# Moving the late streams, the substitution and the mean squares in the recurrence of a two-layer macaron kernel

## The chip, the cores and the metric

The kernel runs on one core of a Trainium2 chip. A core has TensorE (PE, matmuls into PSUM), VectorE (DVE), ScalarE (ACT), GpSimd (POOL) and SyncE (SP, which here issues all DMAs). Each works through its own instructions in the order in which they are written; between engines there are only semaphores: an instruction waits until another engine has raised one. The metric is the device time of one execution in microseconds (us), as the median of several runs; lower is better.

## The reference, cut to what matters

Six residual blocks on x (8 x 1024 x 256, float32): a gated FFN, a gated delta network, the FFN again, a channel mixer with token shift, block-local attention, the mixer again.

```python
x = x + 0.5 * ffn(layernorm(x))        # down(silu(gate x) * up x), int weights / 127
x = x + gdn(layernorm(x))              # below
x = x + 0.5 * ffn(layernorm(x))
x = x + 0.5 * mixer(layernorm(x))      # sigmoid(xr W_r) * (relu(xk W_k)^2 W_v)
x = x + attention(layernorm(x))        # 16 heads of 16, rope, causal in blocks of 64
x = x + 0.5 * mixer(layernorm(x))

gdn:    q, k, v = silu(causal conv of x W), q and k normalised; 16 heads, dk 64, dv 128
S = a_t * (S - b_t * k_t (k_t S)) + k_t v_t
o_t = q_t S
out = rms_norm(o) @ Wo.T
```

## The kernel before

The tokens are taken in 16 groups of 512 (8 sequences of two groups). One pass of the loop does the first FFN and the delta network of one group and, mixed into it, the rest of the network (the *tail*) of the group before. It has three stages: the FFN and projections with convolution, which also prepare the triangular systems of the delta network, and the *recurrence*, which this change is about.

**The recurrence** goes over eight chunks c of 64 tokens; each needs the state S of the one before. In chunk c:
- TensorE: `old_state(c)` = keys times S. VectorE: `right_side(c, 0/1)` (line 922). TensorE: `solve(c, 0/1)` with the inverted system. ScalarE copies the result. TensorE: `new_state(c)`; VectorE: `s_update(c, 0/1)` (line 943), which `old_state(c + 1)` waits for (`s_ready`).
- `keys_t(c + 1)` on TensorE and `keys(c + 1)` on VectorE (line 951) prepare the keys.
- The output of chunk c - 1: `from_state` and `output` on TensorE, squares on ScalarE, `mean_square` on VectorE (lines 958, 962, `ms_ready`), a power on GpSimd (line 1243, `fr_ready`, a reciprocal root), `normalise` on VectorE (line 932, `on_ready`). One chunk later TensorE waits for it in `normal_out` and transposes it (`output_t`); only then may `from_state` write the same banks again.
- From c = 5 on, `projected` on TensorE multiplies 128 tokens of outputs with Wo.

**Inverting the systems.** Each 64 x 64 system has two 32 x 32 diagonal cells. SyncE gathers the cells through device memory, GpSimd inverts them by forward substitution, one row after the other (`substitute(first, last)`, lines 1168 and 1171, then `finish_cells`, lines 1175 and 1177), SyncE spills and scatters them back (`d_back`). TensorE forms the rest in `inverse_q` and `inverse_t`, with a copy on ScalarE after each (`qp_ready`, `ti_ready`). The first four chunks' systems are done ahead of the recurrence, the second four within it: their `inverse_q(1, 0)` stands in chunk 3, where TensorE waits for `d_back`.

**The tail.** On every engine the tail is a generator that is advanced at fixed points: `fill(FILL_FIRST)` for ten steps ahead of chunk 0, then three slots in each chunk (`FILL`, lines 40 and 41), so slot n = 3c + 0, 1, 2. The ten steps do the FFN's hidden tiles; the last two gates of half 1 (`g14`, `g15`) and `down(1)` come in slots 0 and 1. Then two streams run, `late(0)` and `late(1)`, one for each half of 256 tokens, with 20 steps each: 0 transposes x (`x0s`), 1 mixer matmuls (`shift`, on VectorE `mix`, line 592), 2 values, 3 transposes again (`x0a`), 4 queries, keys and values of attention, 5 spread, 6 transposed keys (`kt`), 7 to 13 scores, softmax (`soft`, `sums`) and weighted values (`scaled`), 14 and 15 transposed output (`oa0`) and output matrix, 16 to 19 the second mixer. `LATE_AT` (line 42) says in which slot each stream takes which step, for all engines at once. Step 2 of VectorE ends with statistics and normalisation (line 504); the power for it is `rstd` on GpSimd (line 1089), and `masked_keys` (line 1108) and `rotated` (line 1099) of the attention run there as well.

Results of the tail go through three PSUM banks in turn; `tail_ring` lists them in order of use, and an entry may start when the entry three places before has been read.

The queues around the change: VectorE before runs right_side(c), slot 3c, mean_square(c - 1), slot 3c + 1, s_update(c), keys(c + 1), normalise(c - 1), slot 3c + 2. GpSimd runs slot 3c, a half of the substitution's rows (c = 0 and 1), the power of chunk c - 1, slot 3c + 1, the other half, slot 3c + 2.

## Time and profile before

| | |
|---|---|
| median of 3 runs | 7501.48 us (7497.56 to 7509.38) |
| the profiled execution | 7509.38 us, its span 7506.5 us |
| TensorE, matmuls | 6322.8 us busy, 84% of the span |
| VectorE | 4569.2 us, 61% |
| ScalarE | 2621.5 us, 35% |
| GpSimd | 2269.2 us, 30% |
| mean granted clock of TensorE | 0.914 of full speed |
| DMA | 226.37 MB, mean 30 GB/s |

Busy time is what an engine's own instructions take. A wait appears as idle time in front of an instruction, with the line of the semaphore instruction that the engine's queue passed last (`PEq L2026` is TensorE's queue at line 2026, here the wait for `r_ready`). The granted clock is the share of TensorE's full speed (2.4 GHz) that it was given in a stretch; 0.50 is 1.2 GHz. A matmul in float32 shows as two instructions in the timelines, so 16 calls read x32.

### The profile page before, as it was taken

What the parts mean: (1) busy time and instruction counts of PE and PEld (TensorE: products, weight loads), DVE (VectorE), ACT (ScalarE), POOL (GpSimd) and SP (SyncE); (2) the same over time, 40 slices, a digit from 0 to 9 for tenths busy, and PEclk for the clock granted to TensorE, in tenths of its full rate; (3) what the DMA queues carried; (4) which work ended last, traced back from release to release, by engine and by line L of the source; (5) the groups of instructions that cost most, each with busy time, mean ns of one, the idle gap of its engine ahead of it and who ended that gap; (6) DMA issues with size and microseconds to landing.
All of it is one profiled execution on the core that took longest, in us unless ns stands there. A gap on an engine that the chain in (4) does not pass through costs nothing. (4 is left out here: it accounts for less than half of the span.)

```text
span 7506.5 us, 162627 instructions
## 1 busy us (share of the span) xinstructions
PE 6322.8 (84%) x60192; PEld 4597.0 (61%) x60192; DVE 4569.2 (61%) x9685; ACT 2621.5 (35%) x5275; POOL 2269.2 (30%) x3893
## 2 busy tenths in 40 slices
PE   7888888988888888888888888788888888888887
PEld 4665656656576565756657566565656657566575
DVE  6556575665756657566565656657556575655654
ACT  3324242332423325243252433324233252432421
POOL 2513324141331513315033241423315143151421
PEclk9999898989989999899898989899999898999988
DMA  1110001001010101001110110110101010011000
GB/s 53 32 38 22 27 30 38 29 22 40 20 35 29 32 32 31 23 29 32 41 22 23 35 38 29 22 40 21 35 29 32 35 28 23 29 33 41 22 27 5
DMA packets 376536, 226.37 MB, mean 30 GB/s; under 512 B 336896, under 2 KB 353920, under 8 KB 367488
## 3 DMA queue, kind: packets, MB, share of 16 engines
q1 hardware_dynamic: 375680, 215.29, 9.9%
q8 instruction: 496, 8.13, 0.4%
q14 instruction: 360, 2.95, 0.1%
HBM read 156.54 MB, written 58.72 MB: 29 GB/s over the span
## 5 line engine op out<-in xcount | busy, mean ns | idle before, releaser
L1580 PE MATMUL PS<-BIG 64*64 64x128 f32 (+3 forms) x23200 | 1106.2, 261 | 256.1 <-PEq L2026 116.9
L827 DVE SCALAR_TENSOR_TENSOR PS<-BIG,CW,PS 128x512 f32<-128x512 f32 x1536 | 1155.7, 753 | 203.0 <-DVEq L825 124.8
L1580 PEld LDWEIGHTS PS<-BIG 64*64 64x64 f32 (+2 forms) x23200 | 945.1, 139 | 403.7 <-issue 391.7
L1580 PE MATMUL PS<-XT,BIG 128*128 128x512 f32 x2048 | 1049.2, 645 | 49.5 <-PEq L1891 49.5
L1583 PE MATMUL PS<-CST,BIG 128*128 128x128 f32 x3536 | 585.2, 306 | 330.6 <-PEq L1658 83.1
L1583 PEld LDWEIGHTS PS<-CST,BIG 128*128 128x128 f32 x3536 | 436.4, 155 | 453.2 <-issue 436.4
L1243 POOL TENSOR_TENSOR FR<-MS,NHALF 128x8 f32<-128x8 f32 x128 | 209.9, 1640 | 1517.8 <-POOLq L1242 1341.0
L1580 PEld LDWEIGHTS PS<-XT,BIG 128*128 128x128 f32 x2048 | 394.4, 203 | 390.2 <-issue 381.1
L1089 POOL TENSOR_TENSOR RSTD<-VAR,NHALF 128x2 f32<-128x2 f32 x202 | 142.3, 705 | 1599.1 <-POOLq L1088 1592.4
L1580 PE MATMUL PS<-BIG,CST 128*128 128x256 f32 (+1 forms) x1360 | 504.0, 515 | 109.2 <-PEq L1961 98.1
L1171 POOL TENSOR_TENSOR BIG<-BIG 128x30 f32<-128x30 f32 (+14 forms) x960 | 499.7, 520 | 136.4
L1168 POOL TENSOR_TENSOR BIG<-BIG 128x30 f32<-128x30 f32 (+14 forms) x960 | 474.4, 494 | 187.2 <-POOLq L1232 57.5
L1580 PE MATMUL PS<-XT,WG 128*128 128x256 f32 (+1 forms) x1200 | 442.8, 496 | 42.7 <-PEq L1652 20.9
L1580 PE MATMUL PS<-BIG,VO 128*128 128x256 f32 x2080 | 464.3, 380 | 0.9 <-PEq L2211 0.9
L1580 PEld LDWEIGHTS PS<-BIG,CST 128*128 128x128 f32 x1360 | 265.1, 207 | 325.2 <-issue 299.9
L1580 PEld LDWEIGHTS PS<-CST,BIG 64*64 64x64 f32 (+1 forms) x4224 | 325.0, 164 | 193.7 <-issue 191.1
L1580 PEld LDWEIGHTS PS<-BIG,VO 128*128 128x128 f32 x2080 | 395.3, 191 | 61.6 <-issue 9.0
L958 DVE TENSOR_REDUCE MS<-BIG 128x4 f32<-128x512 f32 x256 | 174.2, 685 | 417.4 <-DVEq L957 417.2
L1580 PE MATMUL PS<-XT,WU 128*128 128x256 f32 (+1 forms) x1200 | 409.4, 465 | 0.0
L1415 ACT ACTIVATE BIG<-PS 128x512 f32<-128x512 f32 x512 | 304.2, 594 | 205.9 <-ACTq L1414 205.7
L1580 PE MATMUL PS<-WD,BIG 128*128 128x256 f32 x1584 | 352.5, 381 | 22.1 <-PEq L1626 18.6
L1580 PE MATMUL PS<-CST,BIG 64*64 64x64 f32 (+1 forms) x4224 | 331.1, 234 | 34.8 <-PEq L1858 25.6
(152 smaller groups left out, 10197.6 us busy)
## 6 DMA issues: line engine op xcount, KB each, us to landing
BIG<-in_wv SPq DMA_DIRECT2D x16, 2048.0 KB, 7.4
BIG<-in_wo SPq DMA_DIRECT2D x16, 2048.0 KB, 8.5
BIG<-in_wq SPq DMA_DIRECT2D x16, 1024.0 KB, 4.9
BIG<-in_wk SPq DMA_DIRECT2D x16, 1024.0 KB, 7.6
cells_in<-BIG SPq DMA_DIRECT2D x128, 128.0 KB, 2.7
BIG<-cells_in SPq DMA_DIRECT2D x32, 512.0 KB, 3.7
cells_out<-BIG SPq DMA_DIRECT2D x32, 512.0 KB, 2.6
cells_nat<-BIG SPq DMA_DIRECT2D x32, 512.0 KB, 3.6
```

Source lines behind the costliest of these rows:

```text
L827: op = v.scalar_tensor_tensor(y, pre[:, j:j + G], CW[:, i * TAPS + j:i * TAPS + j + 1], y, ALU.mult, ALU.add)
L958: v.tensor_reduce(MS[:, 4 * x:4 * x + 4], v3(SQO[c][:, 512 * x:512 * x + 512], 4), AX, ALU.add)
L1089: q.tensor_tensor(out=RSTD[:, 2 * k:2 * k + 2], in0=VAR[:, 2 * k:2 * k + 2], in1=NHALF[:, 0:2], op=ALU.pow).then_inc(rstd_ready, 1)
L1168: q.tensor_tensor(out=tmp, in0=each(cells[:, 0:j, j], j, w), in1=over(cells[:, j, j + 1:SUB], j, w), op=ALU.mult)
L1171: q.tensor_tensor(out=cells[:, 0:j, j + 1:SUB], in0=cells[:, 0:j, j + 1:SUB], in1=tmp, op=ALU.add)
L1243: q.tensor_tensor(out=FR[:, :], in0=MS[:, :], in1=NHALF[:, :], op=ALU.pow).then_inc(fr_ready, 1)
L1415: a.activation(TH[:, (i % 2) * G:(i % 2) * G + G], conv_bank(i), ACT.Tanh, scale=0.5).then_inc(cth_ready, 1)
L1580: return nc.tensor.matmul(out_, l, r, start=start, stop=stop)
L1583: return nc.tensor.matmul(out_, in_, ident, is_transpose=True, start=True, stop=True)
```

## The change

Six edits, all of order. No operation is added or dropped, and no size changes.

1. `LATE_AT`: stream 0 takes its steps 0, 1, 2 in slots 1, 2, 3 instead of 0, 1, 2 (the others stay); stream 1 takes step 1 in slot 5 instead of 4.
2. In slots 0 and 1 the gates and `down(1)` stand ahead of the streams, on all engines and in the ring.
3. VectorE: `mean_square(c - 1)` goes from between slots 3c and 3c + 1 to behind `keys(c + 1)`; `normalise(c - 1)` goes behind slot 3c + 2. In chunk 7 `mean_square` and the `r_free` that lets the next input load follow `s_update`.
4. GpSimd: the substitution of the second half is spread over three chunks (five rows ahead of slot 3c + 1, five behind it), not over two (seven and eight), and the power follows it and slot 3c + 1.
5. ScalarE: in chunk 4 the copy of `inverse_t(1, 1)` stands ahead of slot 12.
6. TensorE: in chunk 4 `inverse_t(1, 1)` with its wait for `ti_ready` stands ahead of slot 12, and `output_t(2, 0)` ahead of `from_state(3)`, behind the second wait for `ti_ready`.

```diff
-LATE_AT = ((0, 1, 2, *range(4, 21)), (3, 4, *range(6, 24)))
+LATE_AT = ((*range(1, 21),), (3, *range(5, 24)))
...
     for n in range(SLOTS):
+        order += {0: ["g14", "g15"], 1: ["d1"]}.get(n, [])
         for h in range(2):
             if n in LATE_AT[h]:
                 order += late_steps(h).get(LATE_AT[h].index(n), [])
-        order += {0: ["g14", "g15"], 1: ["d1"]}.get(n, [])
...
@@ VectorE, tail @@
                 for n in range(SLOTS):
-                    now = [streams[h] for h in range(2) if n in LATE_AT[h]]
-                    for s in now:
-                        next(s)
                     if n == 0:
                         hidden(1, 4)
                         hidden(1, 5)
                     if n == 1:
                         down(1)
+                    now = [streams[h] for h in range(2) if n in LATE_AT[h]]
+                    for s in now:
+                        next(s)
                     if n == 2:
                         normal(1, x, TXN, txn_ready)
...
@@ VectorE, recurrence @@
                     fill(FILL[c][0])
-                    if c >= 1:
-                        mean_square(c - 1)
-                    if c == CHUNKS - 1:
-                        dve.drain().then_inc(r_free, 1)
                     fill(FILL[c][1])
...
                     keys(c + 1)
                     if c >= 1:
+                        mean_square(c - 1)
+                    fill(FILL[c][2])
+                    if c >= 1:
                         normalise(c - 1, 0)
                         normalise(c - 1, 1)
-                    fill(FILL[c][2])
                 last = CHUNKS - 1
                 s_update(last, 0)
                 s_update(last, 1)
+                mean_square(last - 1)
+                dve.drain().then_inc(r_free, 1)
...
@@ GpSimd, recurrence @@
                     fill(FILL[c][0])
-                    if c < 2:
-                        substitute(1 + 15 * c, 8 + 15 * c)
+                    if c < 3:
+                        substitute(1 + 10 * c, 6 + 10 * c)
+                    if c < CHUNKS:
+                        fill(FILL[c][1])
+                    if c < 3:
+                        substitute(6 + 10 * c, 11 + 10 * c)
+                    if c == 2:
+                        finish_cells()
...
-                    fill(FILL[c][1])
-                    if c < 2:
-                        substitute(8 + 15 * c, 16 + 15 * c)
-                    if c == 1:
-                        finish_cells()
+                    if c == CHUNKS:
+                        fill(FILL[c][1])
                     fill(FILL[c][2])
...
@@ ScalarE, recurrence @@
-                    fill(FILL[c][0])
                     if c == 4:
                         inverse_t(1, 1, bank(2))
                         act.drain().then_inc(a_done, 1)
+                    fill(FILL[c][0])
...
@@ TensorE, recurrence @@
                     old_state(c)
-                    if c != 4:
+                    if c == 4:
+                        pe.wait_ge(ti_ready, 1)
+                        pe.sem_inc(ti_ready, -1)
+                        inverse_t(1, 1, bank(2))
+                    else:
                         pe.wait_ge(kh_ready, 1)
                         pe.sem_inc(kh_ready, -1)
                     fill(FILL[c][0])
                     if c == 4:
                         pe.wait_ge(ti_ready, 1)
                         pe.sem_inc(ti_ready, -1)
-                        inverse_t(1, 1, bank(2))
                     if c >= 2:
                         normal_out()
-                    if c >= 2 and c != 4:
                         output_t(c - 2, 0)
```

How it moves the instructions, at three places.

VectorE from keys(1) on, before: the values of half 0 (lines 600 and 602) with their statistics and both normalisations (line 504, half 1 and then half 0) lie ahead of right_side(1) (line 922).

```order
L951 TENSOR_TENSOR BIG<-PS,DCR 128x512 [waits ktr_ps]
L600 SCALAR_TENSOR_TENSOR BIG<-BIG,PS 128x512 [waits v_ps]
L602 SCALAR_TENSOR_TENSOR XB<-BIG,XB 128x512
L491 BN_STATS BST<-XB 128x6 x2
L494 BN_AGGR MVR<-BST 128x2 x2
L496 TENSOR_SCALAR VAR<-MVR 128x2
L504 TENSOR_SCALAR BIG<-XB,MVR,RSTD 128x256 [waits rstd_ready]
L504 TENSOR_SCALAR BIG<-XB,MVR,RSTD 128x256
L504 TENSOR_SCALAR BIG<-XB,MVR,RSTD 128x256 [waits rstd_ready]
L504 TENSOR_SCALAR BIG<-XB,MVR,RSTD 128x256
L922 SCALAR_TENSOR_TENSOR BIG<-PS,NBG,VO 128x128 [waits ks_ps]
```

VectorE from keys(1) on, now:

```order
L951 TENSOR_TENSOR BIG<-PS,DCR 128x512 [waits ktr_ps]
L504 TENSOR_SCALAR BIG<-XB,MVR,RSTD 128x256 [waits rstd_ready]
L504 TENSOR_SCALAR BIG<-XB,MVR,RSTD 128x256
L922 SCALAR_TENSOR_TENSOR BIG<-PS,NBG,VO 128x128 [waits ks_ps]
L922 SCALAR_TENSOR_TENSOR BIG<-PS,NBG,VO 128x128 x3
L922 SCALAR_TENSOR_TENSOR BIG<-PS,NBG,VO 128x128 [waits ks_ps]
L922 SCALAR_TENSOR_TENSOR BIG<-PS,NBG,VO 128x128 x3
L600 SCALAR_TENSOR_TENSOR BIG<-BIG,PS 128x512 [waits v_ps]
L602 SCALAR_TENSOR_TENSOR XB<-BIG,XB 128x512
L491 BN_STATS BST<-XB 128x6 x2
L494 BN_AGGR MVR<-BST 128x2 x2
L496 TENSOR_SCALAR VAR<-MVR 128x2
```

Only the normalisation of half 1 is left ahead of right_side(1); the values of half 0 follow it.

GpSimd from row 29 of the second substitution on, before (the names hold its extent: 128x58 is row 29, 128x30 row 30, 128x1024 the copy in finish_cells): the cells are finished, then come the rotation (1099), a deviation (1089) and the power of chunk 1 (1243).

```order
L1168 TENSOR_TENSOR BIG<-BIG 128x58
L1171 TENSOR_TENSOR BIG<-BIG 128x29x2
L1168 TENSOR_TENSOR BIG<-BIG 128x30
L1171 TENSOR_TENSOR BIG<-BIG 128x30
L1175 MEMSET BIG 128x32
L1177 COPY BIG<-BIG 128x1024
L1099 TENSOR_TENSOR BIG<-BIG 128x512 [waits rope_ready] x2
L1089 TENSOR_TENSOR RSTD<-VAR,NHALF 128x2 [waits var_ready]
L1243 TENSOR_TENSOR FR<-MS,NHALF 128x8 [waits ms_ready]
L1108 TENSOR_TENSOR BIG<-BIG,CST 128x256 [waits qkt_ready]
L1108 TENSOR_TENSOR BIG<-BIG,CST 128x256 x3
```

GpSimd from the power of chunk 0 (1249) on, now:

```order
L1249 TENSOR_TENSOR FR<-MS,NHALF 128x8 [waits ms_ready]
L1099 TENSOR_TENSOR BIG<-BIG 128x512 [waits rope_ready] x2
L1089 TENSOR_TENSOR RSTD<-VAR,NHALF 128x2 [waits var_ready]
L1168 TENSOR_TENSOR BIG<-BIG 128x210
L1171 TENSOR_TENSOR BIG<-BIG 128x21x10
L1168 TENSOR_TENSOR BIG<-BIG 128x198
L1171 TENSOR_TENSOR BIG<-BIG 128x22x9
L1168 TENSOR_TENSOR BIG<-BIG 128x184
L1171 TENSOR_TENSOR BIG<-BIG 128x23x8
L1168 TENSOR_TENSOR BIG<-BIG 128x168
L1171 TENSOR_TENSOR BIG<-BIG 128x24x7
L1168 TENSOR_TENSOR BIG<-BIG 128x150
```

The rotation and the deviation are ahead of rows 21 to 25; the masked keys (1108), rows 26 to 30 and the finish follow them.

VectorE from keys(7) on, before: normalise(5) (932), the values of half 0 (600, 602), the mix of half 1 (586 to 592), right_side(7) (922).

```order
L951 TENSOR_TENSOR BIG<-PS,DCR 128x512 [waits ktr_ps]
L932 TENSOR_TENSOR BIG<-PS,FR 128x512 [waits fr_ready]
L932 TENSOR_TENSOR BIG<-PS,FR 128x512
L600 SCALAR_TENSOR_TENSOR BIG<-BIG,PS 128x512 [waits v_ps]
L602 SCALAR_TENSOR_TENSOR XB<-BIG,XB 128x512
L586 COPY PREV<-XT 128x2 [waits txs_ready]
L588 TENSOR_TENSOR BIG<-XT 128x512
L592 SCALAR_TENSOR_TENSOR BIG<-BIG,MU,XT 128x256 x4
L922 SCALAR_TENSOR_TENSOR BIG<-PS,NBG,VO 128x128 [waits ks_ps]
L922 SCALAR_TENSOR_TENSOR BIG<-PS,NBG,VO 128x128 x3
```

VectorE from keys(7) on, now:

```order
L951 TENSOR_TENSOR BIG<-PS,DCR 128x512 [waits ktr_ps]
L958 TENSOR_REDUCE MS<-BIG 128x4 [waits sqo_ready] x2
L962 SCALAR_TENSOR_TENSOR MS<-MS,ST 128x8
L600 SCALAR_TENSOR_TENSOR BIG<-BIG,PS 128x512 [waits v_ps]
L602 SCALAR_TENSOR_TENSOR XB<-BIG,XB 128x512
L586 COPY PREV<-XT 128x2 [waits txs_ready]
L588 TENSOR_TENSOR BIG<-XT 128x512
L592 SCALAR_TENSOR_TENSOR BIG<-BIG,MU,XT 128x256 x4
L932 TENSOR_TENSOR BIG<-PS,FR 128x512 [waits fr_ready]
L932 TENSOR_TENSOR BIG<-PS,FR 128x512
L922 SCALAR_TENSOR_TENSOR BIG<-PS,NBG,VO 128x128 [waits ks_ps]
L922 SCALAR_TENSOR_TENSOR BIG<-PS,NBG,VO 128x128 x3
```

mean_square(5) (958, 962) is new in front, and normalise(5) stands between the mix and right_side(7).

## Rows read from the trace of the kernel before

**Rows 1.** The page of the profile, busy time of each engine.
```profile
PE 6322.8 (84%) x60192; PEld 4597.0 (61%) x60192; DVE 4569.2 (61%) x9685; ACT 2621.5 (35%) x5275; POOL 2269.2 (30%) x3893
```

**Rows 2.** TensorE's waits: us in total, times, longest.
```profile
PE PS L1580 <- PEq L2026: 116.9, 32, 5.9
```

**Rows 3.** Timeline of TensorE: start, length, operation, idle before it.
```profile
2112.74 5.34 PE L1580 MATMUL PS<-WD,BIG 128*128 128x256 f32 x24
...
2127.42 0.63 PE L1583 MATMUL PS<-CST,BIG 128*128 128x128 f32 x4 [3.68 <-PEq L1658]
...
2136.94 5.38 PE L1580 MATMUL PS<-BIG 64*64 64x128 f32 x48 [5.89 <-PEq L2026]
...
2153.99 1.10 PE L1580 MATMUL PS<-S,KQ 64*64 64x128 f32 x32
...
2160.09 2.79 PE L1580 MATMUL PS<-BIG 64*64 64x128 f32 x48
...
2183.80 3.09 PE L1580 MATMUL PS<-BIG 32*32 32x32 f32 x96 [1.97 <-PEq L2130]
...
2210.49 1.88 PE L1580 MATMUL PS<-BIG 32*32 32x32 f32 x64 [2.23 <-PEq L2114]
...
2223.54 0.87 PE L1580 MATMUL PS<-KQ,BIG 64*64 64x256 f32 x6 [0.99 <-PEq L1711]
...
2262.75 1.94 PE L1583 MATMUL PS<-CST,BIG 128*128 128x128 f32 x8 [3.60 <-PEq L1810]
...
2294.28 2.12 PE L1580 MATMUL PS<-BIG 64*64 64x128 f32 x32 [1.93 <-PEq L2026]
```

**Rows 4.** Timeline of VectorE, chunks 0 and 1.
```profile
2106.00 1.68 DVE L592 SCALAR_TENSOR_TENSOR BIG<-BIG,MU,XT 128x256 f32<-128x256 f32 x4
...
2125.85 1.43 DVE L504 TENSOR_SCALAR BIG<-XB,MVR,RSTD 128x256 f32<-128x256 f32 x2
2134.39 1.36 DVE L504 TENSOR_SCALAR BIG<-XB,MVR,RSTD 128x256 f32<-128x256 f32 x2 [7.12 <-DVEq L502]
...
2138.61 3.00 DVE L592 SCALAR_TENSOR_TENSOR BIG<-BIG,MU,XT 128x256 f32<-128x256 f32 x4
```

**Rows 5.** Timeline of GpSimd, chunks 0 and 1.
```profile
2121.20 0.51 POOL L1168 TENSOR_TENSOR BIG<-BIG 128x184 f32<-128x184 f32 x1
...
2125.76 0.57 POOL L1168 TENSOR_TENSOR BIG<-BIG 128x220 f32<-128x220 f32 x1
...
2133.54 0.71 POOL L1089 TENSOR_TENSOR RSTD<-VAR,NHALF 128x2 f32<-128x2 f32 x1 [0.24 <-POOLq L1088]
...
2142.23 0.58 POOL L1168 TENSOR_TENSOR BIG<-BIG 128x210 f32<-128x210 f32 x1
...
2145.23 1.65 POOL L1243 TENSOR_TENSOR FR<-MS,NHALF 128x8 f32<-128x8 f32 x1 [0.24 <-POOLq L1242]
...
2150.81 0.47 POOL L1168 TENSOR_TENSOR BIG<-BIG 128x130 f32<-128x130 f32 x1
```

**Rows 6.** Windows: busy of PE, PEld, DVE, ACT, POOL, granted clock.
```profile
2137.00:2142.00 5.00, 5.00 (x48) 4.92 (x48) 4.56 (x11) 1.68 (x3) 4.14 (x7) 0.50 0.00 0
...
2210.00:2217.00 7.00, 6.16 (x115) 5.75 (x116) 4.51 (x11) 2.75 (x5) 0.00 (x0) 0.54 0.01 2
...
2262.00:2270.00 8.00, 7.25 (x88) 6.95 (x88) 2.72 (x10) 1.67 (x3) 0.00 (x0) 0.59 0.00 1
...
2290.00:2294.00 4.00, 2.35 (x52) 1.94 (x51) 3.91 (x11) 0.60 (x1) 0.00 (x0) 1.00 0.00 0
```

**Rows 7.** SyncE's issue of the spill; DMA share in 2168 to 2172.
```profile
2158.14 0.34 SPq L418 DMA_DIRECT2D cells_out<-BIG  x1
...
DMA  6999998500000000000000000000000000000000
```

**Rows 8.** Timeline of VectorE, chunk 7.
```profile
2288.00 1.28 DVE L932 TENSOR_TENSOR BIG<-PS,FR 128x512 f32<-128x512 f32 x2
...
2312.44 1.33 DVE L958 TENSOR_REDUCE MS<-BIG 128x4 f32<-128x512 f32 x2
```

More of the change, by code:

```diff
@@ L1403, in tail @@
                 for n in range(SLOTS):
+                    if n == 0:
+                        gate(1, 4)
+                        gate(1, 5)
                     for h in range(2):
@@ L1406, in tail @@
                             next(streams[h])
-                    if n == 0:
-                        gate(1, 4)
-                        gate(1, 5)
                     yield
@@ L1839, in tail @@
                 for n in range(SLOTS):
-                    for h in range(2):
-                        if n in LATE_AT[h]:
-                            next(streams[h])
                     if n == 0:
@@ L1847, in tail @@
                         down(1)
+                    for h in range(2):
+                        if n in LATE_AT[h]:
+                            next(streams[h])
                     if n == SLOTS - 1:
@@ L2122, in recurrence @@
                         output(c - 1, 0)
-                    if c == 4:
-                        pe.wait_ge(ti_ready, 1)
-                        pe.sem_inc(ti_ready, -1)
-                        output_t(c - 2, 0)
                     if c == 3:
```

## The prediction

> **What bounds the kernel now.** I read the page's busy shares first, then TensorE's waits, then the timelines of the engines it waits for, in one of the sixteen groups (2101 to 2320 us, the recurrence with its eight chunks; the dearest wait of the table comes 32 times, two a group, so groups are alike). TensorE is busy 84% of the span [rows 1]; what is left of it is waits, most of them in the recurrence, where TensorE's order is fixed and one late operand stops everything behind it [rows 2]. So the change is worth what it takes from or adds to TensorE's waits in one group, times 16.
>
> In chunk 1 TensorE idles twice: 3.68 us before the transposes of x1s and 5.89 us before the solve [rows 3]. The second ends VectorE's way: it stood 7.12 us for the reciprocal deviation of half 0, and right_side is queued behind that [rows 4]. GpSimd made it only at 2133.54, since rows 8 to 15 of the substitution lay in front (from 2121.20 on) [rows 5]. A wait costs more than itself: after the 5.89 us idle the granted clock is 0.50 (1.2 of 2.4 GHz) and 48 small matmuls take 5.38 us, against 2.79 us in chunk 2 [rows 3, 6]. I charge 2.6 us for that after each of the long idles. After idles near 2 us both are seen: the 1.93 us of chunk 7 stands in a stretch at 1.00, the 2.23 us of chunk 4 ahead of one at 0.54 [rows 3, 6].
>
> **The change part by part**, replayed in the same group. Times are those of the trace before, shifted.
>
> 1. *Slots 0 to 4.* The gates and down(1) now stand ahead of the first stream, steps 0 to 2 of half 0 come a slot later, step 1 of half 1 too. TensorE: gates from 2103.3 to 2106.8, solve(0) to 2108.7, down(1) 5.34 us [rows 3] to 2114.1, transposes, new_state and keys to 2116.9. VectorE takes down(1) and its statistics at 2114.3 to 2116.4 and only then mixes half 0, 2.7 us: TensorE's shift waits to 2119.2, a new idle of 2.3 us. It is done at 2122.9, old_state(1) at 2123.9, the values of half 0 at 2126.0, x1s, from_state and output at 2128.6; right_side(1) is over at 2126.3, so the solve starts there instead of at 2136.94. The 3.68 and the 5.89 us are gone. What is late next is the transposes of x0a: VectorE has to do values (1.5), statistics (1.4), the mix of half 1 and then the normalisation of half 0. The mix's four multiply-adds take 1.68 us when GpSimd is idle and 3.00 us beside its substitution, the normalisation 1.4 us [rows 4], and rows 11 to 15 of the substitution now run there. So 2134.6, an idle of 3.4 us after 2131.4 and some 2 us of half clock. Old_state(2) is over at 2149.5, against 2155.1 before (it started at 2153.99 [rows 3]): **5.6 us gained.** Bounds: 9.7 us if nothing collides and the clock stays up, 2 us if both of the new idles bring the half clock.
>
> 2. *The substitution in three chunks.* Its pieces lie between the boundaries in [rows 5] (row 11 starts at 2125.76, 16 behind the deviation at 2133.54, 21 at 2142.23, 23 behind the power at 2145.23, 26 at 2150.81, and the spill shows the end): rows 11 to 15 take 7.5 us, 16 to 20 8.0, 21 to 25 2.8 + 4.0, 26 to 30 with the copy 4.9 + 2.4. Replayed: first deviation at 2130.2, rows 11 to 20 to 2145.6, the power 1.65, rotation 2.5 to 2149.8. Then GpSimd has to wait for the statistics of half 1 (about 2156.2, from the values matmuls ending 2153.2), which stand ahead in its queue. From 2157.0: 6.8 for rows 21 to 25, 2.3 for the masked keys, 4.9, 2.4: finished at about 2173.4, where before it was 2158.0. Behind it hangs the way of the cells through memory: spill issued at 2158.14, last scatter landing at 2168.8 [rows 7], 10.8 us. They are back at 2184.2. TensorE's inverse_q of chunk 3 needs them. It now gets there, with a wait of under 1 us for masked keys and about 1 us for normalise(1), at 2179.4: a wait of 4.9 us, start 2184.3, against 2183.80 before [rows 3]. **The 5.6 us are gone and 0.5 more, and the half clock behind this idle costs 2.6.** Bounds: 1 us gained to 3 us lost, and 0 to 3 for the clock.
>
> At this collision the Trainium skill, SBUF — State Buffer, section Who interferes with whom, says that a VectorE instruction with two SBUF inputs and a GpSimd instruction that reads SBUF exclude one another and that the one issued second is held. By that rule GpSimd could be the one held as well as VectorE, four times a third of a us on the chain of the cells, 1.3 us a group; by the row it was VectorE that paid (3.00 against 1.68). The sum goes by the row; by the rule it would be some 20 us longer.
>
> 3. *Chunk 4.* inverse_t(1, 1) was behind slot 12 and is now ahead of it. It waits for ScalarE's copy, which comes after VectorE's soft(1, 0), and that is where it was. Before, 2.3 us of slot 12 lay in front of a rest of 2.23 us [rows 3]; now TensorE idles for all of it, 4.4 us, and does slot 12 afterwards. The second wait for ScalarE there goes. **2.1 us lost**, bounds 0 to 3.
>
> 4. *mean_square and normalise.* mean_square ran between right_side and s_update, where VectorE mostly idled for the squares; that it held back scaled(0, 2) cost TensorE 0.99 us in chunk 4 [rows 3]. Now it follows keys, 1.8 us (1.33 for two reductions, drain and a small operation) [rows 8], and normalise (1.28 us) follows the slot's work, right before right_side and after GpSimd's power. In chunks 5 and 6 TensorE needs VectorE in just that stretch: normal_out is passed 0.9 us later, and oa1, which waits for scaled(1, 3), 0.7 us later: **1.7 us**, bounds 0.5 to 3. The 0.99 us of chunk 4 is given back at sc13, where scaled(0, 3) is now behind mean_square. *Chunk 7* is the worst: nothing of slot 21 is on TensorE. VectorE has done s_update and keys at 2288.0, where normalise stood before [rows 8]; now come mean_square to 2289.8, values to 2291.2, mix to 2293.7, normalise to 2295.0. TensorE has finished old_state(7) at 2289.8 and waits 5.2 us for normal_out; transposes, from_state and output follow (2.6 us), so solve(7) starts at 2297.6 at full clock, against 2294.28 [rows 3]: **3.3 us, and 2.6 more at half clock.** Bounds 2 to 6.5.
>
> 5. *At no cost:* the x load is asked for about 3 us later against the group's course, but lands some 1.3 us before VectorE has added projected(2); projected (7 us of matmuls) covers mean_square(6) and normalise(6). WO's load starts earlier and was early. The last tail outside the loop is worth 5 us at most, either way, once.
>
> Sum: 0.5 + 2.6 + 2.1 + 1.7 + 3.3 + 2.6 = 12.8 us a group, 205 us in all. The profiled execution took 7509.38 us (span 7506.5 and 2.9 around it); it would take 7714. It lies 7.9 us over the median of the runs, so by the median 7501.5 + 205 = **7706 us**.
>
> **The rivals.**
> - *The cells are back in time.* Same steps, but GpSimd finishes some 5 us earlier than I replay it. For it: the chain has a hole of 6 us in it (2149.8 to 2156.2) that moves with VectorE's statistics. Against: it would still need 10.8 us of transfers. Then 5.6 - 1.8 (keys and normalise(1)) stays, and 12.8 becomes -3.8 + 2.1 + 1.7 + 5.9 = 5.9 a group: 7596 us.
> - *The clock stays up* in the new idles. For it: the 1.93 us one [rows 3, 6]. Against: the long ones before were followed by it, 0.59 in 2262 to 2270 after 3.60 us [rows 3, 6]. 12.8 - 5.2 = 7.6: 7623 us.
> - *Faster than before:* the stall of chunk 1 was the one that counted. If nothing collides on VectorE and GpSimd, the gain of part 1 is 9.7 us, the cells follow 4 us earlier and TensorE waits 2 us for them; from then on the loss in chunks 3 to 7 (2.1 + 1.7 + 3.3 at full clock, 2 for keys and cells) has to stay under 9.7. It comes out at 0.6 us gained a group, and at 2.6 if chunk 3 waits for nothing: 16 x 2.6 = 42, 7460 us. It decides at the point where the cells are back before 2179.
> - *Worse:* both new idles of chunk 1 at half clock, rotations late: part 1 gains 2, the cells come 3 us later; 12.8 + 3.6 = 16.4: 7764 us.
>
> **How the numbers follow.** Forecast 0.50, cells in time 0.15, clock up 0.13, faster 0.12, worse 0.10. What a measurement of this kernel can tell from no change is 0.2%, 15 us. The faster case gives 0.12; within 15 us lie the ends of the two mild cases and of the faster one, 0.04; slower 0.84. For 8 in 10 the range leaves out the faster case and the far end of the worse one: 7545 to 7785 us, from 2.7 to 17.7 us lost a group.
>
> **What would show it.** Right: TensorE's wait for r_ready in chunk 1 gone (116.9 us in all falls under 40); a wait for d_back of about 5 us in each group where 1.97 stood; a wait for on_ready in chunk 7 of about 5 us; a wait of 2 us for the mixed half 0 in chunk 0; a wait for ti_ready of 4.4 us where 2.23 stood; more of the recurrence at granted clock 0.50. Wrong: if the wait before inverse_q stays near 2 us, part 2 is mis-sized and the gain of part 1 is kept; if solve(7) follows old_state(7) as before, part 4 is.

## The result and the profile after

| | before | after |
|---|---|---|
| median | 7499.52 us (4 runs, 7497.31 to 7509.38) | 7726.18 us (4 runs, 7718.63 to 7734.81) |
| ratio | 1 | 1.030, 95% interval 1.028 to 1.032 |
| span of the profiled execution | 7506.5 us | 7723.9 us |
| mean granted clock | 0.914 | 0.904 |

The change makes the kernel 227 us slower, 14.1 us in each of the 16 groups; 7706 was forecast. No engine has more to do. The busy times on the page of after, against [rows 1], are nearly the same (TensorE's 51 us more, for the same number of matmuls, go with the lower mean clock):

```profile
PE 6374.1 (83%) x60192; PEld 4627.0 (60%) x60192; DVE 4577.7 (59%) x9685; ACT 2620.1 (34%) x5275; POOL 2256.2 (29%) x3893
```

So the time is in TensorE's waits. The table of waits of after (us in total, times, longest):

```profile
PE PS L1586 <- PEq L2078: 166.8, 75, 5.1
...
PE PS L1583 <- PEq L1714: 119.8, 36, 4.9
...
PE PS L1583 <- PEq L2131: 96.2, 16, 6.8
...
PE PS L1583 <- PEq L2113: 75.0, 16, 5.5
```

The 116.9 us for `r_ready` [rows 2] are gone from the list. In their place stand `on_ready` (L2078, `normal_out`), the scores' wait for masked keys (L1714), the wait ahead of `inverse_q` (L2131, 31.5 us before) and `ti_ready` (L2113). The timeline of TensorE, same group as in [rows 3], where it waited; this trace runs 48.67 us later than that of before at the start of the group's chunk 0:

```profile
2168.91 3.44 PE L1583 MATMUL PS<-BIG,WKR 128*128 128x256 f32 x8 [3.29 <-PEq L1655]
2184.93 0.63 PE L1586 MATMUL PS<-CST,BIG 128*128 128x128 f32 x4 [2.88 <-PEq L1661]
2214.99 1.22 PE L1583 MATMUL PS<-BIG 64*64 64x256 f32 x8 [1.70 <-PEq L1714]
2236.67 5.52 PE L1583 MATMUL PS<-BIG 32*32 32x32 f32 x96 [6.70 <-PEq L2131]
2265.82 2.92 PE L1583 MATMUL PS<-BIG 32*32 32x32 f32 x80 [5.52 <-PEq L2113]
2290.11 1.54 PE L1583 MATMUL PS<-KQ,BIG 64*64 64x256 f32 x6 [4.90 <-PEq L1714]
2297.25 0.63 PE L1586 MATMUL PS<-CST,BIG 128*128 128x128 f32 x4 [1.25 <-PEq L2078]
2321.88 0.91 PE L1586 MATMUL PS<-CST,BIG 128*128 128x128 f32 x4 [4.16 <-PEq L1813]
2355.01 1.09 PE L1586 MATMUL PS<-CST,BIG 128*128 128x128 f32 x4 [5.11 <-PEq L2078]
```

Read against [rows 3], less 48.67: chunk 1's 3.68 and 5.89 us are gone, and `old_state(2)` (2198.08, so 2149.4) is 4.6 us earlier than before. At `inverse_q` of chunk 3 (2188.0 against 2183.80) the gain is gone and 4.2 us with it. By `old_state(4)` 5.6 us are lost, at the scores of chunk 4 (L1714) 8.6, in chunk 6 11.1, in chunk 7 16.4. The `old_state(0)` of the next group, before and after:

```profile
2556.62 1.07 PE L1580 MATMUL PS<-S,KQ 64*64 64x128 f32 x28
```

```profile
2620.52 1.07 PE L1583 MATMUL PS<-S,KQ 64*64 64x128 f32 x28
```

It comes 63.90 us later, so this group lost 15.2 us, and 1.2 of the 16.4 are given back behind chunk 7. The group is dearer than the mean of 14.1: its wait ahead of `inverse_q` is 6.70 us, the mean of the sixteen is 6.0 (96.2 in all).

### The profile page after: what moved, and what is told of

It is laid out like the page before. It is cut to its first block and busy times, and to the rows that moved or that the text cites. A ratio compares the mean times of both kernels' runs of the same rounds, so it can differ in the third digit from the quotient of the medians.

```text
span 7723.9 us, 162627 instructions
## 1 busy us (share of the span) xinstructions
PE 6374.1 (83%) x60192; PEld 4627.0 (60%) x60192; DVE 4577.7 (59%) x9685; ACT 2620.1 (34%) x5275; POOL 2256.2 (29%) x3893
## 5 line engine op out<-in xcount | busy, mean ns | idle before, releaser
L1583 PE MATMUL PS<-BIG 64*64 64x128 f32 (+3 forms) x23200 | 1074.9, 260 | 278.8 <-PEq L2131 96.2
L1583 PEld LDWEIGHTS PS<-BIG 64*64 64x64 f32 (+2 forms) x23200 | 924.6, 139 | 405.3 <-issue 391.2
L1586 PE MATMUL PS<-CST,BIG 128*128 128x128 f32 x3536 | 613.0, 315 | 431.4 <-PEq L2078 166.8
L1586 PEld LDWEIGHTS PS<-CST,BIG 128*128 128x128 f32 x3536 | 454.6, 159 | 573.5 <-issue 554.2
L943 DVE SCALAR_TENSOR_TENSOR S<-S,CE,PS 128x128 f32<-128x128 f32 x1024 | 275.8, 341 | 221.9 <-DVEq L940 221.9
```

The lines of the kernel that those rows point to most:

```text
L943: i = v.scalar_tensor_tensor(S[:, new + m * DV:new + m * DV + DV], S[:, old + m * DV:old + m * DV + DV], CE[:, decay_at(c, m):decay_at(c, ...
L1583: return nc.tensor.matmul(out_, l, r, start=start, stop=stop)
L1586: return nc.tensor.matmul(out_, in_, ident, is_transpose=True, start=True, stop=True)
```

## Experiments: the edits one by one

Each was timed beside the kernel before, whose median moved between 7497 and 7505 us from one experiment to the next; a difference of that size between two experiments tells nothing.

**Edits 1 and 2 alone** (`LATE_AT`, and the gates and `down(1)` ahead of the streams).

```diff
-LATE_AT = ((0, 1, 2, *range(4, 21)), (3, 4, *range(6, 24)))
+LATE_AT = ((*range(1, 21),), (3, *range(5, 24)))
... edit 2 as above, on all engines
```

> The kernel before with the slots of the change alone (steps 0 to 2 of half 0 a slot later, gates and down(1) ahead of the streams), all else as before. Theory (each part has its own price): the 4.6 us a group that the changed kernel had gained at old_state(2) are kept, since GpSimd finishes the cells where it did before and nothing in chunks 3 to 7 is touched: 16 x 4.6 = 74 us faster, about 7426 us, with no wait for the cells over 2 us. Rival (the slots are what brings the loss, and the other edits only go with them): slower than 7500.

Measured: 7499.95 us, ratio 0.9994 (0.998 to 1.0005). The 74 us of the theory were not gained. In its trace the two waits that the changed kernel has are joined by a third. TensorE:

```profile
2116.17 3.75 PE L1580 MATMUL PS<-BIG,WKR 128*128 128x256 f32 x8 [3.50 <-PEq L1652]
2133.73 0.63 PE L1583 MATMUL PS<-CST,BIG 128*128 128x128 f32 x4 [2.95 <-PEq L1658]
2145.66 3.39 PE L1580 MATMUL PS<-BIG,WKR 128*128 128x256 f32 x8 [3.62 <-PEq L1652]
```

and GpSimd and VectorE ahead of the third one:

```profile
2141.17 1.65 POOL L1243 TENSOR_TENSOR FR<-MS,NHALF 128x8 f32<-128x8 f32 x1 [0.24 <-POOLq L1242]
...
2142.96 1.29 DVE L932 TENSOR_TENSOR BIG<-PS,FR 128x512 f32<-128x512 f32 x2 [4.67 <-DVEq L931]
2144.17 0.68 DVE L615 TENSOR_TENSOR BIG<-PS,CST 128x512 f32<-128x512 f32 x1
2144.77 0.75 DVE L620 TENSOR_TENSOR BIG<-PS,CST 128x256 f32<-128x256 f32 x2
```

The shift of half 1, now in slot 5, needs a PSUM bank that VectorE's rotation (L615, L620) has to read first. The rotation is queued behind normalise(0), that waits 4.67 us for the power, and the power lies behind GpSimd's rows. So `old_state(2)`, which the changed kernel reaches 4.6 us earlier, gains only together with edit 3, which moves normalise behind the slot.

**Edit 3 alone** (`mean_square` and `normalise` moved, the power behind slot 3c + 1, the substitution in two chunks as before).

```diff
@@ VectorE, on the kernel before @@
                     fill(FILL[c][0])
-                    if c >= 1:
-                        mean_square(c - 1)
...
                     keys(c + 1)
                     if c >= 1:
+                        mean_square(c - 1)
+                    fill(FILL[c][2])
+                    if c >= 1:
                         normalise(c - 1, 0)
                         normalise(c - 1, 1)
-                    fill(FILL[c][2])
...
@@ GpSimd, ahead of the power @@
+                    if c < CHUNKS:
+                        fill(FILL[c][1])
+                    if c < 2:
+                        substitute(8 + 15 * c, 16 + 15 * c)
...
```

> The kernel before with mean_square, normalise and the power behind them moved as in the change, nothing else. Theory: chunks 0 to 3 stay as they are, chunk 5 loses 1.2, chunk 6 1.1, chunk 7 5.0 us, with a wait of 5 us for normal_out in chunk 7: 7.3 x 16 = 117 us slower, 7617 us. Rival (VectorE idles enough for it; the loss at normal_out in the changed kernel comes from the lag that the cells brought): within 20 us of 7500.

Measured: 7714.3 us, ratio 1.028 (1.027 to 1.030): 13.4 us a group, nearly the whole loss of the change, where the theory had 117 us in all and the rival nothing: both missed. The wait for `normal_out` in chunk 7 came (5.11 us), but chunk 1 keeps its waits, and new ones begin in chunk 2:

```profile
2211.07 0.63 PE L1586 MATMUL PS<-CST,BIG 128*128 128x128 f32 x4 [1.40 <-PEq L2078]
...
2238.13 2.11 PE L1583 MATMUL PS<-BIG 32*32 32x32 f32 x78 [3.17 <-PEq L2133]
```

This trace runs 51.43 us later than that of before at the start of the group, so `inverse_q` starts at 2186.7: 2.9 us are lost by then, and the rest behind it.

**Edit 4 alone** (three chunks; the power between the two halves of each).

```diff
-                    if c < 2:
-                        substitute(1 + 15 * c, 8 + 15 * c)
+                    if c < 3:
+                        substitute(1 + 10 * c, 6 + 10 * c)
... the second half and the finish likewise
```

> The kernel before with GpSimd's substitution in three chunks alone; the power stays between the halves. Theory: the stall ahead of right_side(1) shrinks from 7.1 to about 2 us (5 gained a group), but the cells are back some 16 us later and TensorE waits for them in chunk 3: start of inverse_q about 4 us later than before, and 2.6 for the half clock, 6.8 us a group, 7609 us. Rival (the transfers are hidden anyway, what counts is GpSimd's hold on the deviation): 5 us a group faster, 7420 us.

Measured: 7590.33 us, ratio 1.012 (1.009 to 1.013), 5.7 us a group, with a wait of 7.73 us ahead of `inverse_q`. The late cells were foreseen in kind and nearly in size.

**Edits 5 and 6 alone** (chunk 4).

```diff
@@ TensorE; ScalarE's copy is moved likewise @@
-                    if c != 4:
+                    if c == 4:
+                        pe.wait_ge(ti_ready, 1)
+                        pe.sem_inc(ti_ready, -1)
+                        inverse_t(1, 1, bank(2))
+                    else:
...
                     fill(FILL[c][0])
                     if c == 4:
                         pe.wait_ge(ti_ready, 1)
                         pe.sem_inc(ti_ready, -1)
-                        inverse_t(1, 1, bank(2))
... output_t(2, 0) moves as in edit 6
```

> Edits 5 and 6 alone on the kernel before: in chunk 4 inverse_t(1, 1) with its copy ahead of slot 12, output_t(2, 0) behind the second wait. Prediction's term: 2.1 us a group, 34 us, 7533 us, with a wait for ti_ready of 4.4 us in place of 2.23. As read in the trace of the changed kernel: 3.7 us a group less the 0.99 us that is saved there, 43 to 59 us, 7542 to 7558 us. Rival: chunk 5 has room and gives the loss back: under 15 us.

Measured: 7532.3 us, ratio 1.004 (1.003 to 1.005): 2.0 us a group, the prediction's term. The wait ahead of `inverse_t(1, 1)`, 2.23 us in [rows 3], is 5.01 here (4.4 forecast).

Alone, then: 0, +215, +91 and +32 us, 338 in all; together 227. The parts don't add up, so each was also taken back, or its cause removed, in the changed kernel.

## Experiments: the changed kernel with one part undone

**Edit 3 taken back.**

```diff
@@ VectorE, on the changed kernel @@
+                    if c >= 1:
+                        mean_square(c - 1)
                     fill(FILL[c][1])
...
                     if c >= 1:
-                        mean_square(c - 1)
-                    fill(FILL[c][2])
-                    if c >= 1:
                         normalise(c - 1, 0)
                         normalise(c - 1, 1)
+                    fill(FILL[c][2])
...
@@ GpSimd, behind the power @@
+                    fill(FILL[c][1])
+                    if c < 3:
+                        substitute(6 + 10 * c, 11 + 10 * c)
...
```

> The changed kernel with edit 3 taken back (mean_square, normalise and the power stand where they stood before the change); slots, the substitution over three chunks and chunk 4 as changed. Theory A (the parts as they measured alone): the slots alone were worth 0 and the substitution alone 91 us, chunk 4 is put at 2.1 to 3.7 us a group, 34 to 59 us; with edit 3 gone normalise(0) again holds back the rotation and the bank of k1s, so the slots bring nothing: 7625 to 7650 us. Theory B (the sum of the prediction): without part 4 (1.7 + 3.3 + 2.6 = 7.6 us a group) 122 us less than the changed kernel, 7604 us, with normal_out of chunk 7 not waited for.

Measured: 7640.93 us, ratio 1.018 (1.017 to 1.020). Theory A's range holds it. Beside the other five edits, edit 3 costs 85 us, 5.3 a group; alone it cost 13.4. The `inverse_q` of chunk 3:

```profile
2215.93 5.52 PE L1580 MATMUL PS<-BIG 32*32 32x32 f32 x96 [6.81 <-PEq L2128]
```

This trace runs 27.24 us later than that of before at the start of the group, so `inverse_q` starts at 2188.7, no earlier than in the changed kernel (2188.0). Up to there edit 3 costs nothing where the cells are late.

**Edit 4 taken back.**

```diff
-                    if c < 3:
-                        substitute(1 + 10 * c, 6 + 10 * c)
+                    if c < 2:
+                        substitute(1 + 15 * c, 8 + 15 * c)
... the second half and the finish likewise
```

> The changed kernel with edit 4 taken back: the rows of the substitution in two chunks as before (the power still behind slot 3c + 1). Theory A: the 6.70 us wait for d_back in chunk 3 and its half clock go and nothing takes their place: the changed kernel lost 4.2 us there against the time before and had gained 4.6 at old_state(2), so 7 us a group at full effect with 1.4 us of clock: 8.4 x 16 = 134 us less, about 7590 us. Rival: moving mean_square and normalise lost 2.9 us by the end of inverse_q in chunk 3 even with the substitution as before (the run of edit 3 alone), so the wait shrinks to about 3 us and only the slots' 4.6 us stay: 13.4 - 4.6 = 8.8 us a group, 7640 us.

Measured: 7739.04 us, ratio 1.032 (1.030 to 1.033): not 90 or 135 us less than the changed kernel, but no less at all. Both expectations fall, though the wait ahead of `inverse_q` did shrink to 3.16 us. TensorE:

```profile
2193.24 0.63 PE L1586 MATMUL PS<-CST,BIG 128*128 128x128 f32 x4 [2.96 <-PEq L1661]
2215.21 1.09 PE L1586 MATMUL PS<-CST,BIG 128*128 128x128 f32 x4 [4.06 <-PEq L2078]
2245.02 5.47 PE L1583 MATMUL PS<-BIG 32*32 32x32 f32 x96 [3.16 <-PEq L2131]
```

`normal_out` of chunk 2 now waits 4.06 us: in this order rows 16 to 30 and the finish stand ahead of the power of chunk 0. GpSimd's queue is late either for the power or for the cells. That fits the run of edit 3 alone, where the same two waits are 1.40 and 3.17.

**The same rows, placed in GpSimd's idle time.** GpSimd stands 21.43 us in slot 1 of the changed kernel, for the statistics behind `down(1)`, and 26.65 us in the kernel before (first line before, second after):

```profile
2120.52 0.70 POOL L1089 TENSOR_TENSOR RSTD<-VAR,NHALF 128x2 f32<-128x2 f32 x1 [26.65 <-POOLq L1088]
...
2165.30 0.71 POOL L1089 TENSOR_TENSOR RSTD<-VAR,NHALF 128x2 f32<-128x2 f32 x1 [21.43 <-POOLq L1088]
```

Rows 1 to 21 go ahead of that wait, where rows 1 to 5 stood (1 to 7 in the kernel before), meant to have neither the power nor the cells late.

```diff
@@ GpSimd, on the changed kernel @@
-                    if c < 3:
-                        substitute(1 + 10 * c, 6 + 10 * c)
+                    if c < 2:
+                        substitute(*((1, 22), (22, 27))[c])
...
-                    if c < 3:
-                        substitute(6 + 10 * c, 11 + 10 * c)
-                    if c == 2:
+                    if c == 1:
+                        substitute(27, 31)
                         finish_cells()
```

> The changed kernel with the same rows of the substitution on GpSimd at other places: rows 1 to 21 in chunk 0 ahead of slot 1, where GpSimd otherwise stands about 23 us for down(1), rows 22 to 26 behind slot 3, rows 27 to 30 and the finish behind slot 4, with the power of chunk 0 behind them. Theory A (GpSimd's queue is what binds chunks 1 to 3 of the changed kernel, and taking edit 4 back did not help only because rows 16 to 30 then lay in front of the power of chunk 0, which normal_out in chunk 2 waited 4.06 us for): the wait of 6.70 us for d_back goes and nothing takes its place, with 1.4 to 3.1 us of clock: 8 to 10 us a group less than the changed kernel, 7570 to 7600 us, slower than before by the chunks 4 to 7 alone. Rival B (chunks 4 to 7 or VectorE's order bind anyway, and the time moves to the next wait as it did when edit 4 was taken back): 7690 us or more.

Measured: 7615.24 us, ratio 1.016 (1.014 to 1.018). 111 us less than the changed kernel; theory A had 126 to 156, rival B at most 36. The wait for the cells is thus worth about half of the loss; what the other kernel with the rows early adds to this reading stands below. A wait ahead of `inverse_q` remains. What ends it is ScalarE, not the cells. The lines are, in this order, ScalarE, VectorE, TensorE and SyncE:

```profile
2192.75 0.63 ACT L1340 ACTIVATE BIG<-BIG 128x512 f32<-128x512 f32 x1 [7.49 <-ACTq L1339]
2193.58 0.60 ACT L1472 ACTIVATE VO<-PS 128x512 f32<-128x512 f32 x1 [0.20 <-ACTq L1470]
...
2187.12 1.29 DVE L932 TENSOR_TENSOR BIG<-PS,FR 128x512 f32<-128x512 f32 x2 [0.25 <-DVEq L931]
2188.32 2.15 DVE L922 SCALAR_TENSOR_TENSOR BIG<-PS,NBG,VO 128x128 f32<-128x128 f32 x8
...
2191.93 0.69 DVE L642 TENSOR_TENSOR BIG<-BIG,AMX 128x512 f32<-128x512 f32 x1
...
2194.47 4.74 PE L1582 MATMUL PS<-BIG 32*32 32x32 f32 x96 [3.16 <-PEq L2130]
...
2167.42 1.18 SPq L428 DMA_DIRECT2D BIG<-cells_nat  x2
```

The last scatter of the cells was issued at 2167.4. TensorE started at 2194.47, 0.3 us after ScalarE's copy of the output (2193.58 and 0.60), which frees the bank that `inverse_q` writes (`copied()`, one line ahead of the wait for `d_back`). The copy is queued behind an exponential, and that behind VectorE's L642. Edit 3 puts normalise(1), 1.29 us, in front of right_side(3) and so of L642; that fits the difference between this 3.16 and the 1.97 of before.

**Cover for the clock in chunk 7.** 28 transposes whose results nobody reads, into the idle ahead of `normal_out`.

```diff
                     if c >= 2:
+                        if c == CHUNKS - 1:
+                            for _ in range(WARM):
+                                tr(cols(bank(2), 0, P), ident)
                         normal_out()
```

> The changed kernel with 28 transposes of 128 x 128, whose results nobody reads, on TensorE ahead of the wait for normal_out in chunk 7 (about 3 us of work inside the idle of 5.11 us). Theory: the idle itself keeps its length, but TensorE's clock is not at 1.2 GHz behind it; by the prediction's term (2.6 us a group) 42 us less than the changed kernel, 7684 us, and the granted clock behind normal_out is 1.00 in place of about 0.5. Rival: the clock behind that idle costs nothing (TensorE is waiting for others in the solve and after it anyway): 0 to 10 us less. Against both: the extra work overruns the idle and costs.

Behind `normal_out`, a window of after (its length, busy time of PE, PEld, DVE, ACT, POOL, granted clock):

```profile
2355.00:2359.00 4.00, 3.99 (x48) 3.67 (x50) 1.93 (x8) 0.60 (x1) 0.00 (x0) 0.50 0.00 0
```

then this kernel's timeline of TensorE and the window behind it:

```profile
2343.90 3.28 PE L1587 MATMUL PS<-CST 128*128 128x128 f32 x28
2349.08 0.63 PE L1587 MATMUL PS<-CST,BIG 128*128 128x128 f32 x4 [1.90 <-PEq L2079]
```

```profile
2349.00:2354.00 5.00, 4.92 (x90) 4.44 (x92) 2.00 (x8) 1.71 (x4) 0.00 (x0) 1.00 0.01 3
```

The clock stayed at 2.4 GHz, and in this group the way from `normal_out` to the `projected` matmuls fell from 12.43 to 10.24 us. But the time is 7719.19 us, ratio 1.029 (1.027 to 1.031), 7 us under the changed kernel, inside the intervals of both; the spans differ by 17. The rival's 0 to 10 us is what was measured: half clock behind this idle cost 0.4 to 1.1 us a group, not the 2.6 of the sum.

## Experiments: a better order

**Only step 2 of half 0 a slot later**, on the kernel before.

```diff
-LATE_AT = ((0, 1, 2, *range(4, 21)), (3, 4, *range(6, 24)))
+LATE_AT = ((0, 1, *range(3, 21)), (3, 4, *range(6, 24)))
```

> The kernel before with one number moved: step 2 of half 0 (values, statistics, normalisation) in slot 3 instead of 2, so behind right_side(1) on VectorE; steps 0 and 1 and the order of gates and down(1) as before. Theory: the 3.68 and 5.89 us waits of chunk 1 go and no wait for the mix of half 0 comes in chunk 0; x0a is late next (idle about 5 us, at GpSimd's row 15): 4 to 6 us a group, 7405 to 7436 us, a little faster than with all slots moved. Rival (the wait only moves, to x0a): within 20 us of 7500.

Measured: 7456.89 us, ratio 0.995 (0.993 to 0.997), under both kernels but between what theory (7405 to 7436) and rival expected. The 5.89 us wait is gone as in the changed kernel, but the transposes of x0a wait 3.94 us and `old_state(1)` 2.22.

**Only the rows of the substitution early**, on the kernel before.

```diff
-                        substitute(1 + 15 * c, 8 + 15 * c)
+                        substitute(*((1, 22), (22, 27))[c])
...
-                    if c < 2:
-                        substitute(8 + 15 * c, 16 + 15 * c)
                     if c == 1:
+                        substitute(27, 31)
                         finish_cells()
```

> The kernel before with only the rows of the substitution early, as in the version with the values late. Theory A: the 5.89 us that TensorE waits for right_side(1) come from the rows 8 to 15 in front of half 0's deviation; they go with most of the 2.6 us of half clock behind them, and so do the 1.97 us for d_back: 6 to 10 us a group, 7340 to 7400 us. Rival B: the deviation waits for VectorE's statistics of half 0 (2132.5 at the earliest in the trace before, 1 us ahead of where it ran) and not for the rows: under 2 us a group, 7470 us or more.

Measured: 7389.42 us, ratio 0.985 (0.983 to 0.987), 108 us faster than before: theory A. The waits of its group in chunks 1 and 3, TensorE, and the last scatter of the cells, SyncE:

```profile
2091.99 1.09 PE L1582 MATMUL PS<-CST,BIG 128*128 128x128 f32 x4 [2.99 <-PEq L1657]
2141.59 4.71 PE L1579 MATMUL PS<-BIG 32*32 32x32 f32 x96 [1.97 <-PEq L2129]
...
2116.73 1.26 SPq L428 DMA_DIRECT2D BIG<-cells_nat  x2
```

The solve of chunk 1 no longer waits. The 1.97 us ahead of `inverse_q` did not move at all, although the last scatter of the cells was issued 24.9 us before it started: theory A was wrong in that piece. The 1.97 us of [rows 3] never were the cells. ScalarE's copy of the output ends 0.3 us ahead of `inverse_q` in this kernel (2141.59) and in the kernel before (2183.80):

```profile
2140.69 0.60 ACT L1469 ACTIVATE VO<-PS 128x512 f32<-128x512 f32 x1 [0.20 <-ACTq L1467]
```

```profile
2182.90 0.60 ACT L1470 ACTIVATE VO<-PS 128x512 f32<-128x512 f32 x1 [0.20 <-ACTq L1468]
```

This run also corrects the reading of the one before it. Early rows bring 108 us to the kernel before and 111 to the changed one, and between the two versions with early rows lie 226 us, as much as between the two without. GpSimd's lateness costs the same on both sides: before, TensorE pays for it ahead of the solve of chunk 1, after, ahead of `inverse_q` of chunk 3. The change as a whole moved that stall and did not make it dearer, although edit 4 alone did, by 91 us. The 226 us are what the slots, edit 3 and edits 5 and 6 cost together where GpSimd is on time; alone they measured 0, 215 and 32.

**Both together.**

> The kernel before with step 2 of half 0 a slot later (the version that took 7457 us) and the rows of the substitution early: rows 1 to 21 ahead of slot 1 in GpSimd's idle of 23 us, 22 to 26 ahead of the power of chunk 0, 27 to 30 and the finish behind slot 4. Theory A: the wait for x0a (3.94 us) shrinks to about 1, since the deviation comes at 2107 instead of 2110.5 and the mix loses its neighbour, and the 1.59 us for d_back goes: 4.5 us and some clock a group, 80 to 110 us less, 7350 to 7380 us. Rival B: x0a is bound by VectorE's own queue (values, statistics, mix) and keeps 3 us: 7410 to 7430 us.

Measured: 7404.59 us, ratio 0.987 (0.986 to 0.989), under rival B's range and over theory A's. It is 52 us less than with the values late alone, half of what the rows gained by themselves, and not less than with the rows alone. x0a keeps 2.61 us and `old_state(1)` 2.21 us, nearer to rival B than to A's 1 us. Once the deviation is on time, moving the values gains nothing and makes these two waits.

**Rows early, and half 1 normalised first in slot 2.**

```diff
+                    if n == 2:
+                        normal(1, x, TXN, txn_ready)
                     for s in now:
                         next(s)
...
-                    if n == 2:
-                        normal(1, x, TXN, txn_ready)
```

> The kernel before with the rows of the substitution early and, on VectorE, the normalisation of half 1 in slot 2 ahead of the values of half 0 instead of behind them and their statistics. Theory: in the version with the rows early TensorE still waits 2.99 us for x1s in chunk 1 while VectorE does the values of half 0 (1.4 us) and their statistics (1.4 us) before it normalises half 1, whose deviation had been there since 2086.5; with the order turned x1s waits for nothing and the values come 0.8 us later, where TensorE has no wait: 2.5 to 3 us a group and little clock, 40 to 60 us under the 7389 us of the rows early alone, 7330 to 7350 us. Rival: right_side(1) or the copy after x1s then ends last, since VectorE's queue up to right_side(1) holds the same work in either order: solve(1) starts when it did, under 10 us gained.

Measured: 7398.53 us, ratio 0.987 (0.985 to 0.989), the same as with the rows early alone (0.985). The rival holds, and the trace shows it:

```profile
2098.35 0.63 PE L1582 MATMUL PS<-CST,BIG 128*128 128x128 f32 x4
2104.45 4.50 PE L1579 MATMUL PS<-BIG 64*64 64x128 f32 x48 [3.58 <-PEq L2025]
```

The transposes of x1s wait for nothing, and the solve behind them waits 3.58 us for right_side(1), at the end of the same stretch of VectorE's queue.

## Why the prediction came out near, step by step

The total was near (12.8 us a group forecast, 14.1 measured), and most waits appeared where they were forecast. Several terms were not what they were said to be, and that they balanced was luck.

- *Part 1* said 5.6 us gained at `old_state(2)`; it was 4.6. The new idles were forecast at 2.3 and 3.4 us and came at 3.29 and 2.88. Right in mechanism. Not seen: without edit 3 the gain does not exist, since the bank behind the rotation waits for normalise(0), as the run of edits 1 and 2 showed.
- *Part 2* is the step that failed in size: 0.5 us lost at `inverse_q`, it was 4.2. The forecast start was 2184.3, the measured one 2188.0. SyncE issued the spill at 2175.4 (less 48.67), 2 us after the replayed 2173.4, and from there to `inverse_q` it took 12.6 us and not the 10.8 read from [rows 7]. The step also took the 1.97 us of [rows 3] for the wait for `d_back`, because the queue passed that line last, although by its own rows the cells had landed at 2168.8, 15 us ahead. By the runs with the rows early they are ScalarE's copy, and with edit 3 the copy alone holds TensorE for 3.16. Of the 6.70 us only some 3.5 are the cells. The spill was issued at 2224.09. The DMA engines' share in the changed kernel from 2223 to 2238, in forty slices, shows the last transfer ending at about 2235.8:

```profile
DMA  0000089999991000104940599979997971000000
```

So the transfers took about 11.7 us against 10.8, and 0.9 us more passed until TensorE started, where the replay had 0.1.

- *Half clock in chunk 3* stood at 2.6 us. The 96 small matmuls took 5.52 against 3.09 us, but the loss only grew from 4.2 to 5.6 by `old_state(4)`, 1.4 us.
- *Part 3*: 2.1 us; alone 2.0. In the changed kernel 3.0 by the scores of chunk 4, as the idle was 5.52 and not 4.4.
- *Part 4*: 1.7 us in chunks 5 and 6, measured 2.5; `normal_out` of chunk 7 waits 5.11, forecast 5.2; chunk 7 costs 5.3, forecast 3.3 + 2.6. Its clock term is not borne out in the time (0.4 to 1.1 us). As the price of the edit 7.6 us was wrong both ways: 13.4 alone, 5.3 beside the others. Part 4 named no loss in chunks 2 and 3; alone the edit loses 2.9 us by `inverse_q` of chunk 3 (late power, late copy), and beside the late cells it loses nothing there. What the rest of the difference is, no run tells.
- *No term* stood for the 1.2 us that the end of the group gives back.

4.2 + 1.4 + 3.0 + 2.5 + 5.3 - 1.2 = 15.2 in this group; the mean of the sixteen is 14.1, since the replayed group is a dear one. The missing 3.7 us of part 2 and what part 3 and chunks 5 and 6 took more (0.9 and 0.8) are in part balanced by the clock terms, that were too dear, by what is given back, and by the cheaper groups. Of the rivals, the faster one is excluded, and "the cells are in time" with it. The sum of "worse" adds 3.6 us of lost gain, where by the prediction's own chain only the 3 us of the later cells would count (15.8 us a group, 7754 us in place of 7764). "The clock stays up" was wrong as to the clock and right in that it is worth little.

By cause the sum was less right than in total. It charged the whole gain of part 1 and more to the late cells, and 7.6 us to edit 3. The runs say that the first is an exchange of one GpSimd stall for another, and that edit 3 with chunk 4 carries the loss: what they cost alone adds up to 247 us, with the slots beside them the kernel lost 239, with everything 227.

Left open: what the slots are worth inside the changed kernel, since no run took them back alone; 247 against 239 gives 8 us as an estimate. Why the transfers of the cells took 0.9 us longer is open too.

## What to carry to other kernels

Look at the helper engine's idle time before you move its work between slots: rows 8 to 21 of the substitution stood behind a wait of 26.65 us, and moving them ahead of it gained 108 us, more than any rearrangement of the other engines that was tried. A chain that is shared by two consumers (here the power and the cells on GpSimd) has to be replayed for both, as relieving one can delay the other. And price an edit in company as well as alone: here 338 us of single prices make 227.

## What the runs showed of the chip that was not expected

The idle time that is written against a line is not always the wait of that line. The 1.97 us written against `d_back` stayed when the last scatter of the cells was issued 24.9 us ahead of `inverse_q` in place of 19.2; the copy behind the semaphore waited for just before, `ot_free`, had ended 0.3 us ahead of it in both.

A slow clock can cost less than the matmuls behind it lose: 2.2 us saved behind `normal_out` of chunk 7, with the granted clock at 1.00 in place of 0.50, came back as 0.4 to 1.1 us a group. Where the rest went is not shown.

VectorE and GpSimd slow each other. In the changed kernel the mix's four multiply-adds took 2.40 us (1.68 alone, [rows 4]) and the row of 128x220 beside them 0.86 us (0.57 in [rows 5]):

```profile
2180.25 0.68 DVE L588 TENSOR_TENSOR BIG<-XT 128x512 f32<-128x512 f32 x1
2181.02 2.40 DVE L592 SCALAR_TENSOR_TENSOR BIG<-BIG,MU,XT 128x256 f32<-128x256 f32 x4
...
2180.37 1.12 POOL L1089 TENSOR_TENSOR RSTD<-VAR,NHALF 128x2 f32<-128x2 f32 x1 [7.87 <-POOLq L1088]
2181.47 0.86 POOL L1168 TENSOR_TENSOR BIG<-BIG 128x220 f32<-128x220 f32 x1
```

The deviation took 1.12 us there against 0.71. The Trainium skill, SBUF — State Buffer, section Who interferes with whom, calls the shared ports an exclusive lock; the trace agrees that either engine may be the one held, as the prediction weighed, by 0.3 to 0.4 us an instruction on GpSimd's side. The deviation started 0.12 us behind L588, which kept its 0.68 us.
